# Loading and projection order of the front of an adaLN block: activations first, scale and shift blocks in pairs, first key units held in six banks

## The edit

x is loaded ahead of the modulation blocks, which start when the sixth tile of x has landed; small constants are loaded later, and only their users wait for them. The first eight modulation blocks alternate scale and shift, so that each pair gives a quarter of the rows of `hT`. The first six key units hold six banks at once and take a quarter of their 16 matmuls after each pair (`pe_held`); units 6 and 7 follow. The two value blocks come third and fourth (before: fourth and fifth). The queue then takes modulation blocks 8, 9, projection block 2, 10, 11, block 3, 12, 13, block 4, 14, 15, block 5, 16, 17, block 6, 18, 19, block 7, and 20 to 22. Blocks 8 to 22 of the modulation have new steps, and block 23, the last of the last gate, is loaded after step 63 into a place of its own and used at step 69; the third Wo block, which goes into the same place, waits for it. The bias row for the first four Wo units gets its own small buffer, loaded at step 41. Scores 16 to 31 stand on steps 71 to 76 (before: 71 to 78). Wo units use two banks up to unit 7, then three.

```diff
-BLOCKS = [("wkt", 0), ("wkt", 1), ("wqt", 0), ("wvt", 0), ("wvt", 1), ("wqt", 1), ...
+BLOCKS = [("wkt", 0), ("wkt", 1), ("wvt", 0), ("wvt", 1), ("wqt", 0), ("wqt", 1), ...
-MODS = [4, 5, 6, 7, 0, 1, 2, 3] + list(range(8, 24))
-for _i in range(8):
-    MOD_STEP[8 * (_i // 2) + (2, 5)[_i % 2]] = 8 + _i
-for _i in range(6):
-    MOD_STEP[32 + 8 * (_i // 3) + (1, 4, 6)[_i % 3]] = 16 + _i
-MOD_STEP[50] = 22
-MOD_STEP[53] = 23
+MODS = [4, 0, 5, 1, 6, 2, 7, 3] + list(range(8, 24))
+MOD_STEP = {_p: 8 + _i for _i, _p in enumerate(
+    [11, 14, 19, 22, 26, 29, 33, 36, 39, 43, 46, 49, 52, 55, 58, 69])}
+FRONT = 8
+HELD = 6
-    SCORES.setdefault(... else 71 + (_a - 16) // 2, []).append(_a)
+    SCORES.setdefault(... else 71 + (_a - 16) * 3 // 8, []).append(_a)
+def wo_bank(w):
+    return w % 2 if w < 8 else (7, 0, 1)[(w - 8) % 3]
 def mod_at(i):
-            if i < 22:
-                return i % 2, i // 2 + 1
-            return 1, i - 10
+            if i < 20:
+                return slot_s[i % 2], ld_s[i % 2], i // 2 + 1
+            if i < 23:
+                return slot_s[1], ld_s[1], i - 9
+            return wo_blk[2], ld_wo[2], 1
 def sync_prog(s):
+                    s.dma_start(identf[:], dram["ident"]).then_inc(ident_ld, 16)
+                if t == 3:
                     s.dma_start(rtf[0], dram["rt"]).then_inc(const_sp, 16)
...
                 if p == 41:
+                    s.wait_ge(bo_st, 16)
+                    s.dma_start(bo_first, bod[:, 0:512]).then_inc(rvj_ld, 16)
...
+            put_mod(s, 3)
             s.wait_ge(po_mm, 32)
 def load_mod(g, i):
-            if i >= 22:
+            if i == 23:
+                g.wait_ge(u_mm, STEPS)
+            elif i >= 20:
                 g.wait_ge(mod_mm, i)
 def gpsimd_prog(g):
-            load_mod(g, 0)
-            load_mod(g, 1)
...
-            for i in range(2, 8):
+            g.wait_ge(x_ld[5], 16)
+            for i in (0, 1):
                 load_mod(g, i)
             g.wait_ge(ln_tr, 8)
             load_blk(g, 0)
-            for i in (8, 9):
+            for i in range(2, 8):
                 load_mod(g, i)
             g.wait_ge(ln_tr, 16)
             load_blk(g, 1)
...
             g.wait_ge(u_mm, STEPS)
             load_wo(g, 1)
-            load_wo(g, 2)
+            load_mod(g, 23)
             for p in range(STEPS, LAST):
                 w = p - STEPS
+                if w == 5:
+                    g.wait_ge(mod_mm, 24)
+                    load_wo(g, 2)
+        def pe_held(t, q):
+            w, ld, nth = blk_at[0]
+            if q == 0:
+                t.wait_ge(ld, 16 * nth)
+            t.wait_ge(aff_a, 2 * q + 2)
+            t.wait_ge(aff_v, 2 * q + 2)
+            for u in range(HELD):
+                for ic in range(4 * q, 4 * q + 4):
+                    ins = t.matmul(P[u], w[:, ic * 512 + (u // 2) * 128:ic * 512 + (u // 2) * 128 + 128],
+                                   hT[:, ic * 1024 + (u % 2) * 512:ic * 1024 + (u % 2) * 512 + 512],
+                                   start=(ic == 0), stop=(ic == NIC - 1))
+                if q == 3:
+                    ins.then_inc(u_mm, 1)
 def pe_wo(t, w):
             if w == 0:
+                t.wait_ge(rvj_ld, 48)
+            elif w == 4:
                 t.wait_ge(bo_ld, 16)
 def tensor_prog(t):
-            for i in range(4):
-                pe_ln(t, 2 * i)
-                pe_ln(t, 2 * i + 1)
-                pe_mod(t, i)
-            for i in range(4, 8):
-                pe_mod(t, i)
+            for n in range(6):
+                pe_ln(t, n)
+            t.wait_ge(scol_done, 1)
+            pe_mod(t, 0)
+            for n in range(6, 8):
+                pe_ln(t, n)
+            pe_mod(t, 1)
+            for q in range(4):
+                pe_held(t, q)
+                if q < 3:
+                    pe_mod(t, 2 * q + 2)
+                    pe_mod(t, 2 * q + 3)
+            for p in range(HELD, FRONT):
+                pe_proj(t, p)
```

More of the change, by code:

```diff
@@ L121, in _prep @@
     return in_maps
-BLOCKS = [("wkt", 0), ("wkt", 1), ("wqt", 0), ("wvt", 0),
-          ("wvt", 1), ("wqt", 1), ("wqt", 2), ("wqt", 3)]
+BLOCKS = [("wkt", 0), ("wkt", 1), ("wvt", 0), ("wvt", 1),
+          ("wqt", 0), ("wqt", 1), ("wqt", 2), ("wqt", 3)]
 STEPS = 64
-MODS = [4, 5, 6, 7, 0, 1, 2, 3] + list(range(8, 24))
-MOD_STEP = {}
-for _i in range(8):
-    MOD_STEP[8 * (_i // 2) + (2, 5)[_i % 2]] = 8 + _i
-for _i in range(6):
-    MOD_STEP[32 + 8 * (_i // 3) + (1, 4, 6)[_i % 3]] = 16 + _i
-MOD_STEP[50] = 22
-MOD_STEP[53] = 23
+MODS = [4, 0, 5, 1, 6, 2, 7, 3] + list(range(8, 24))
[3 more added lines that the diff above has]
+HELD = 6
 SCORES = {}
 for _a in range(32):
-    SCORES.setdefault(56 + (_a * 7) // 16 if _a < 16 else 71 + (_a - 16) // 2, []).append(_a)
+    SCORES.setdefault(56 + (_a * 7) // 16 if _a < 16 else 71 + (_a - 16) * 3 // 8, []).append(_a)
 NORM_SEQ = [2, 3, 0, 1, 4, 5, 6, 7]
@@ L149, in qk_unit @@
 def qk_unit(s):
-    if 0 <= s < 24:
+    if 0 <= s < 16:
         return s
-    if 40 <= s < 64:
+    if 32 <= s < 64:
         return s - 16
@@ L164, in wo_tile, with wo_before @@
     return 4 + (w - 16) // 4, (w - 16) % 4
+def wo_bank(w):
+    return w % 2 if w < 8 else (7, 0, 1)[(w - 8) % 3]
+def wo_before(w):
+    return max([v + 1 for v in range(w) if wo_bank(v) == wo_bank(w)], default=0)
 def wo_done(m):
@@ L324, in _build @@
         const_sp = sem("const_sp")
+        crow_ld = sem("crow_ld")
+        ident_ld = sem("ident_ld")
         const_pool = sem("const_pool")
@@ L459, in _build @@
         bo_row = trig[0:1, :]
+        bo_first = sm(4352, 1024, BF16)[0:1]
         evt = [r4f[:, 6144:6656], r4f[:, 6656:7168]]
@@ L515, in _build @@
                   (slot_q[5], ld_q[5], 1), (slot_q[3], ld_q[3], 3),
-                  (slot_q[6], ld_q[6], 1), (slot_s[0], ld_s[0], 12)]
+                  (slot_q[6], ld_q[6], 1), (slot_s[0], ld_s[0], 11)]
         def mod_at(i):
-            if i < 22:
-                return i % 2, i // 2 + 1
-            return 1, i - 10
+            if i < 20:
[3 more added lines that the diff above has]
+            return wo_blk[2], ld_wo[2], 1
         def feat_of(n):
@@ L547, in sync_prog @@
         def sync_prog(s):
-            s.dma_start(scolf[:], dram["crowp"]).then_inc(const_sp, 16)
+            s.dma_start(scolf[:], dram["crowp"]).then_inc(crow_ld, 16)
             for t in range(8):
@@ L564, in sync_prog @@
                         put_mod(s, (i - 8) // 4)
-                if 32 <= p < 40:
-                    t = p - 32
+                if 24 <= p < 32:
+                    t = p - 24
                     s.wait_ge(u_ev, p + 1)
@@ L586, in sync_prog @@
                     s.wait_ge(u_q, 3 * 48)
-                    s.wait_ge(bo_st, 16)
                     s.dma_start(bo_row, bod).then_inc(bo_ld, 16)
@@ L667, in load_mod @@
         def load_mod(g, i):
-            half, _ = mod_at(i)
-            if i >= 22:
+            place, done, _ = mod_at(i)
+            if i == 23:
+                g.wait_ge(u_mm, STEPS)
+            elif i >= 20:
                 g.wait_ge(mod_mm, i)
@@ L672, in load_mod @@
                 g.wait_ge(mod_mm, i - 1)
-            g.dma_start(slot_s[half].rearrange("p (c n) -> p c n", c=NIC),
-                        dram["wmod"][MODS[i]]).then_inc(ld_s[half], 16)
+            g.dma_start(place.rearrange("p (c n) -> p c n", c=NIC),
+                        dram["wmod"][MODS[i]]).then_inc(done, 16)
         def load_blk(g, c):
@@ L722, in gpsimd_prog @@
             load_blk(g, 1)
-            for i in (10, 11):
+            for i in (8, 9):
                 load_mod(g, i)
@@ L726, in gpsimd_prog @@
             load_blk(g, 2)
-            for i in (12, 13):
+            for i in (10, 11):
                 load_mod(g, i)
@@ L730, in gpsimd_prog @@
             load_blk(g, 3)
-            for i in (14, 15):
+            for i in (12, 13):
                 load_mod(g, i)
@@ L734, in gpsimd_prog @@
             load_blk(g, 4)
+            for i in (14, 15):
+                load_mod(g, i)
+            g.wait_ge(u_mm, 32)
+            load_blk(g, 5)
             for i in (16, 17):
@@ L737, in gpsimd_prog @@
             load_blk(g, 6)
[L738 to L741, removed]
+            for i in (18, 19):
                 load_mod(g, i)
-            g.wait_ge(mod_mm, 21)
+            g.wait_ge(mod_mm, 19)
             load_blk(g, 7)
-            for i in (22, 23):
+            for i in (20, 21, 22):
                 load_mod(g, i)
-            g.wait_ge(mod_mm, 24)
+            g.wait_ge(mod_mm, 23)
             load_wo(g, 0)
@@ L872, in mod_bank @@
         def mod_bank(i):
-            if i < 4:
-                return P[0][:, 4 * i:4 * i + 4]
             if i < 8:
-                return P[6 if i % 2 else 1][:, 0:4]
+                return P[6 + i % 2][:, 0:4]
             return P[7][:, 4 * (i % 4):4 * (i % 4) + 4]
         def pe_mod(t, i):
[L880 to L883, removed]
+            place, done, nth = mod_at(i)
```

(83 more changed lines are left out.)

1 line of the change is left out of this document (removed).

## The computation

```python
mod = (silu(c) @ wmod).reshape(4, 6, 1, -1)                 # six rows of 2048 per batch row
sa, ca, ga, sb, cb, gb = (mod[:, i] for i in range(6))      # shift, scale, gate; twice
ga, gb = sign(ga) * max(|ga|, 0.25), sign(gb) * max(|gb|, 0.25)
h = layernorm(x) * (1 + ca) + sa
x = x + ga * attn(h)        # q, k, v projections (+ bias), rotary, sin/cos features of q/|q| and
                            # k/|k|, per position: qp (16 x F) . kp (8 x F) . v, then Wo and bo
h = layernorm(x) * (1 + cb) + sb
x = x + gb * moe(h)         # 8 experts, top 2, and a shared expert
```

## Where the time went without the edit

| what | before |
|---|---|
| time, median of 3 (lowest to highest) | 1766.33 us (1762.26 to 1769.61) |
| the profiled execution: its time / span of its slowest core | 1778.77 / 1776.9 us |
| spans of the eight cores | 1728.0 to 1776.9 us |
| busy share: TensorE / VectorE / ScalarE / GpSimd | 77% / 30% / 23% / 26% |
| chain that ended last: DMA / TensorE / issue | 39% / 38% / 11% |
| first step of projection, first step of Wo, start of the experts' first load in the chain | about 152, 545 and 745 us |

### Profiler output for the unedited kernel

One profiled execution on the slowest core, in us unless ns is written; L12 is line 12 of the kernel. 1 busy time (PEld: TensorE's weight loads), 2 busy tenths in 40 slices (PEclk: granted clock), 3 DMA queues, 4 the chain that ended last, 5 costly groups with the idle time before them and its releaser, 6 DMA issues.

```text
span 1776.9 us, 32146 instructions; the slowest of 8 cores (1728.0 to 1776.9 us)
## 1 busy us (share of the span) xinstructions
PE 1359.8 (77%) x10465; PEld 865.8 (49%) x10465; DVE 524.7 (30%) x1043; ACT 416.5 (23%) x746; POOL 454.4 (26%) x544
## 2 busy tenths in 40 slices
PE   0625999768778967877699999999996677778673
PEld 0523554334344423333367766766674455556452
DVE  0711564004454445542241111111110131123154
ACT  0521444103343223310132221222121111111110
POOL 1000000000001345515311111111011466555653
PEclk9757999978999978888899999999998788878786
DMA  9999999999908254493969999999999999999983
GB/s 178 224 167 169 167 181 168 175 175 167 130 1 190 48 189 155 106 167 66 253 148 170 177 174 176 176 165 178 177 215 210 198 215 206 211 223 197 227 262 128
DMA packets 98292, 306.90 MB, mean 173 GB/s; under 512 B 22905, under 2 KB 40777, under 8 KB 89826
## 3 DMA queue, kind: packets, MB, share of 16 engines
q0 software_dynamic: 48864, 218.37, 71.0%
q1 hardware_dynamic: 49282, 86.48, 16.7%
HBM read 446.93 MB, written 54.68 MB: 282 GB/s over the span
## 4 chain that ended last, share of the span: by engine, by line
DMA 39%; PE 38%; issue 11%; DVE 6%; ACT 3%; POOL 1%; SPq 1%; DVEq 0%; another core or an unknown queue 0%; ACTq 0%; POOLq 0%
DMA BIG<-w13p 11%; PE pb L1116 10%; PE pb L1070 7%; DMA BIG<-wmod 6%; PE pb L1007 6%; PE pb L952 4%; DMA BIG<-yd 4%; PE pb L1157 4%; DMA BIG<-wqt 3%; DMA yd<-BIG,SM 3%; DMA BIG<-wkt 3%; DMA out<-BIG 3%; DMA BIG<-w2p 2%; DMA ebc<-ebias 2%; DMA SM<-dmod 2%
## 5 line engine op out<-in xcount | busy, mean ns | idle before, releaser
L1116 PE MATMUL pb<-BIG 128*128 x2944 | 385.4, 271 | 19.9 <-DMA BIG<-w13p 15.0
L1116 PEld LDWEIGHTS pb<-BIG 128*128 128x128 bf16 x2944 | 282.3, 96 | 108.4 <-issue 33.0
L1157 PE MATMUL pb<-BIG 128*128 x1288 | 207.1, 308 | 94.9 <-issue 73.6
L952 PE MATMUL pb<-BIG 128*128 128x512 bf16 x1024 | 248.3, 396 | 17.8 <-DMA BIG<-wkt 12.5
L1157 PEld LDWEIGHTS pb<-BIG 128*128 128x128 bf16 x1288 | 140.0, 109 | 146.7 <-issue 116.4
L826 POOL DMA_INDIRECT yd<-BIG,SM x144 | 149.4, 1038 | 143.4 <-ACT BIG L1436 99.2
L810 POOL DMA_DIRECT2D BIG<-w13p x128 | 67.7, 534 | 389.8 <-PE pb L1116 284.6
L952 PEld LDWEIGHTS pb<-BIG 128*128 128x128 bf16 x1024 | 100.2, 101 | 132.7 <-issue 37.9
L1664 DVE SCALAR_TENSOR_TENSOR SM<-pb,SM 128x128 bf16<-128x128 f32 x184 | 56.5, 346 | 344.8 <-ACT SM L1398 301.0
L1070 PE MATMUL pb<-BIG 128*128 128x512 bf16 x512 | 127.0, 404 | 26.8 <-issue 25.0
L1007 PE MATMUL pb<-BIG 128*128 128x512 bf16 x512 | 132.2, 411 | 13.0 <-ACT BIG L1284 13.0
(11 more groups left out here) (160 smaller groups left out, 1425.3 us busy)
## 6 DMA issues: line engine op xcount, KB each, us to landing
BIG<-w13p POOLq DMA_DIRECT2D x128, 512.0 KB, 34.5
BIG<-wmod POOLq DMA_DIRECT2D x24, 2048.0 KB, 30.1
BIG<-w2p POOLq DMA_DIRECT2D x64, 512.0 KB
BIG<-yd SPq DMA_DIRECT2D x64, 256.0 KB
BIG<-xin SPq DMA_DIRECT2D x8, 1024.0 KB
BIG<-wqt POOLq DMA_DIRECT2D x4, 2048.0 KB, 39.6
BIG<-wot POOLq DMA_DIRECT2D x4, 2048.0 KB, 19.3
BIG<-xown SPq DMA_DIRECT2D x8, 1024.0 KB, 6.5
```

The source lines that it names most:

```text
L952: ins = t.matmul(P[p % 2], lhs, rhs, start=(ic == 0), stop=(not is_v and ic == NIC - 1))
L1116: ins = t.matmul(P[q % 6][:, 256 * h:256 * h + 256], xgT(j)[:, ic * 128:(ic + 1) * 128], BIG[:, RING[r]:RING[r] + 4096][:, bass.ds(expert_ ...
L1157: ins = t.matmul(P[m % 4][:, 256 * h:256 * h + 256], hTr[hc][:, j * 128:(j + 1) * 128], BIG[:, UNIT[u]:UNIT[u] + 4096][:, bass.ds(expert_a ...
```

## On the chip

The kernel now needs 1.2% less time.

The changed kernel takes 1746.27 us (median of ten) against 1766.37 us before: 0.988 of it, 95% interval 0.9854 to 0.9905, or 20 us less. In some runs the cores of one die get a lower clock and take some per cent longer; ratios and intervals leave these runs out. The forecast was 1730 us. The profiled execution took 1754.38 us, with spans of 1698.6 to 1752.8 us (before 1728.0 to 1776.9 us).

A forecast was written before the change was run, and what follows sets the result against it. Full DMA engines were taken to bound the front up to about 475 us, with TensorE following the data. The terms 34 + 8 + 5 - 10 gave 37 us less, kept by the experts: 1730 us, range 1708 to 1754.

The forecast's parts named there:

- +34 (scores start earlier): Step 56, where the scores begin: comes some 34 us earlier, with fewer blocks ahead and steps 53 to 55 overlapping loads.
- +8 (bias row): Wo units: the wait of 8.21 us for the bias row goes.
- +5 (second scale and shift): After the scores: about 5 of the 9.53 us wait are covered, since the scores end two steps earlier.
- -10 (last gate block late): Steps 64 to 69: block 23 needs about 32 us, step 69 comes after 24; the cost is some 10 us.
- Putting x first: Front: bytes stay the same, scale and shift complete near 140 us, step 8 starts near 167 us instead of 190.
- lead of 23 us at step 8: Front: TensorE runs into the same full queues, so most of the 23 us turn into waits for later blocks.
- Two blocks fewer ahead of the scores: Before step 56: 22 modulation blocks must have landed instead of 24, worth 25 us.
- steps 53 to 55 to overlap the loads: Just before the scores: these steps, 15 us, stood behind the last modulation block and now overlap the loads.
- the premise that they stay full: Front, up to about 475 us: the DMA engines are full, share 1.01 at 174 GB/s, and bound it.
- The way to the other side: Blocks 20 to 23 and third Wo block: waits of 15 to 20 us each eat the gain; 1778 us with lower experts' clock.

The follow-up runs named there:

- the new front alone: Kernel before with only x first, scale and shift blocks in pairs and six held units: 1769.33 and 1783.41 us against a median of 1769.43 us.

## Looking back

### Why the prediction was right in its direction and half the size

The forecast was 1730 us, 37 us less, made up of +34 (scores start earlier), +8 (bias row), +5 (second scale and shift) and -10 (last gate block late). Measured are 20 us less, 1746.27 against 1766.37 us (ratio 0.988, 0.9854 to 0.9905).

The main cause of the measured gain is the late half of the change: the last two modulation blocks are used behind the start of the scores, the last of them and the first bias row have places of their own, and the scores end two steps earlier. With this half alone, front and block order as before, the kernel took 0.9904 of the time before (0.9873 to 0.9936), against 0.988 for the whole change.

- **Putting x first was to leave scale and shift complete near 140 us, and its lead of 23 us at step 8 to turn into waits.** The second part held: the new front alone left the products of the last two modulation blocks at 437.9 and 460.2 us (438.2 and 459.5 before), started the first Wo unit 8.5 us later, and gave no shorter time. The first part was wrong: the last product of scale and shift started at 150.2 us (139.2 before), since the first key block is loaded ahead of six of the eight blocks, and step 8 started at 180 to 181 us on the eight cores, not at 167.
- **Two blocks fewer ahead of the scores were to be worth 25 us, steps 53 to 55 to overlap the loads, and step 56 to come some 34 us earlier: the term that was mis-sized.** (Its parts, 25 and 15 us, add up to 40; why it took 34 is not said.) The first score came 20.8 us earlier (453.3 against 474.1 us). Of that, 10.2 us are the overlap: the score now follows the last block's product in 4.4 us instead of 14.6. The other 10.6 us are all that was left of the 25. The count of bytes was right: up to that product the DMA engines had work for 437.1 us instead of 460.8 (share times length, mean of the eight cores), 23.7 us less. What failed is the premise that they stay full. They stood idle for 13.2 us more, nearly all of it between 150 and 250 us (work for 88.0 us of the 100, 101.0 before), because the first two later blocks are used at steps 11 and 14, not 2 and 5, hold both slots, and leave 33 us in which no load is asked for. The gap goes with the new block order: with the late half and the order but the old front there is work for 85.0 us, with the order as before for 100.5 us. What closing the gap would bring is not shown: with the first two products three steps earlier it only moved behind 220 us, and the first score stayed at 453.4 us. The 13 us are at most a bound, as TensorE's own work comes next: with the late half alone, which has no gap, the last block ahead of the scores is used at 409 us, TensorE is busy for 44 to 47 of the 50 us from 405 us on, and the first score comes at 455.8 us, 18.3 us earlier than before (mean of six cores).
- **The way to the other side, blocks that go one at a time through one slot.** Two such trips stand ahead of the scores in both kernels, 48.7 us before and 45.3 us after on core 7. The DMA engines are full in both (share 1.04 and 1.02), so the trips of 20 to 26 us are long because other loads move beside them; they are not what cut the gain.
- **The wait of 8 us for the bias row was to go.** It went, and its gain was spent at once. The first Wo unit ended 25.1 us earlier, 6.0 more than it started. By the eighth unit 7.8 us were gone again (9.0 on core 7, where the trace has 1.2 us for the second Wo block, 4.1 us for the last modulation block, 1.8 us for the latter's product, which now stands there, and 2.8 us more for the unit behind it, 6.46 us at a granted clock of 0.58 instead of 3.62). The own row is worth more than it looks: with the two blocks moved but no row of its own, TensorE waited 15.7 to 26.8 us for it, and the kernel was slower than before (1.0092).
- **About 5 of the 9.53 us for the second scale and shift were to be covered.** Too small, and for another reason: six score steps are worth 11.4 us at the last Wo unit (713.2 us, 724.6 with eight). The load itself still takes 8.92 us in the chain; but a Wo unit no longer waits 12.1 us for the copy of the last scores, which had stood on ScalarE's list behind work that needed that load.
- **The late gate block was to cost some 10 us.** About right: from the eighth to the last Wo unit the kernel with eight score steps takes 160.1 us, against 151.9 before, 8.2 us; and with the block ahead of the Wo blocks again this stretch is 6.7 us shorter. But that saved nothing in all (1747.17 us): the first and the eighth Wo unit then end 4 to 5 us later.
- **The sum.** At the last Wo unit: 19.1 + 6.0 - 7.8 - 8.2 + 11.4 = 20.5 us, measured 20.2; the experts keep 18.6 on the mean of the cores. All are differences of the same marks, so that they add up proves little.

What stays open: whether the block order, 3.2 us at the last Wo unit beside the late half, shows in the time of the slowest core (0.9895 with it, 0.9904 without, intervals overlapping); whether the new front costs something in the end (0.9943 against 0.9904 with the old block order, and 2.5 us at the last Wo unit, but overlapping intervals); and what the new block order would give with full DMA engines throughout.

### What to carry to other kernels

Where full DMA engines set when a stage starts, count the bytes ahead of it, but then check that they stay full: a product that is moved to a later step frees its slot later, and here the DMA engines lost 13 us in a gap 200 us ahead of the stage, of the 25 us that two blocks fewer should bring. Check too what TensorE's own work allows once the loads no longer bind. A wait that is taken away is worth its length only up to the next load asked for at the same moment; here a bias row's 6 us went to a Wo block and a gate block. And when a wait names an in-order engine, look at what stands ahead of the awaited work on its list: moving the last scores two steps forward was worth 11.4 us, the new front nothing that a run shows.

### What the runs showed of the hardware that was not expected

Requests in small pieces held the queue that asks for them. The value rows come back in pieces of some 256 bytes (7,794 packets for 1.99 MB from 400 to 455 us on core 7). Written by SyncE's queue they landed up to 104 us after they were asked for while the DMA engines were full, and reading them back kept that queue for 46.8 us, up to 22.5 us for one of eight requests of 256 KB; GpSimd's queue asked for 2 MB in large pieces in 0.53 us. On core 7 after, the timeline of SyncE's queue:

```profile
403.09 46.78 SPq L587 DMA_DIRECT2D BIG<-vscr  x8
449.97 0.51 SPq L593 DMA_DIRECT2D SM<-bod  x1
```

Everything behind it on that queue, the own bias row too, starts at 450 us. The Trainium skill ("DMA: Bandwidth & Descriptors", section "Why small descriptors are slow (HBM only)") says that short descriptors to or from HBM pay a fixed overhead each. No run here varies the size of the pieces, so the runs show the long hold and not its cause.

Work in small portions also pays with the clock. The last quarter of the six held units, 24 products of 512 columns, took 8.10 us on core 5 (6.7 to 7.9 us on the other five cores whose trace has all 24), where a dense unit of 16 takes 3.45 us, which would be 5.2 us for 24:

```profile
154.82 8.10 PE pb L961 x24
```

The granted clock from 140 to 160 us was 0.50 on core 5 and 0.57 on the other seven; ahead of the last modulation block's product TensorE had stood idle for 10.0 us on core 5, and for 3.0 us more ahead of the quarter. The Trainium skill ("TensorE: Matmul & The Clock Gate", section "What's actually happening") has two levels, 1.2 and 2.4 GHz; 0.50 is the lower one, and 0.57 a mean between them.
